# Constant bf16 products of TensorE in eight of its waits, in a fused chain of attentions and feed-forward layers

## The chip, the cores and the metric

The kernel runs on one core of a Trainium2 chip. The metric is the device time of one execution in microseconds (us). Engines are named as in the profile: PE (TensorE), PEld (its weight loads), DVE (VectorE), ACT (ScalarE), POOL (GpSimd), SP (SyncE, which issues the transfers).

## The reference

Sixteen sequences of 100 rows and 256 features pass through four layers in a row; a context of 361 rows for each sequence serves all of them. Everything is float32.

```
x = L0(x, ctx)   # x = ln(x + mha16(x, causal)); x = ln(x + mha16(x, ctx)); x = ln(x + ff_gelu(x))
x = L1(x, ctx)   # x += mha4(x, x); x += swiglu(x); x += mha4(x, ctx); x += swiglu(x)
x = L2(x, ctx)   # n = rms(x); gates from n; h_t = (1-gate) h + gate z_t + g_t h, over 100 steps
                 # x += h_seq + mha8(n Wq, ctx) + 0.1 v; x += ff_gelu(rms(x))
x = L3(ctx, x)   # tanh([x, softmax(x ctx') ctx] W + b) + x
```

## The kernel before

All sequences stay on the chip, features on partitions, in two chunks of 128 (DC = 2). The 1600 rows (16 batches of S = 100) are worked on in NG = 4 groups of N = 400 columns. The stages follow one another: attention s0 (self, L0), attention c0 (to the context), feed-forward f0, attention s1, feed-forward f1, attention c1, feed-forward f2, the gates of L2, attention c2 with the recurrence's 100 steps laid between its pieces, feed-forward ft, and L3.

**Order of work.** Each engine has a program of its own, and every engine works strictly in the order of its program. The order inside an attention is written out by hand as a string of tokens for each batch (ORDER): T is a round of score maxima for the next batch (`pe_tops`, `pe_four_tops`), X the transposition of these maxima (`pe_turn`, L563, "the turn"), R a round of scores for the probabilities (`pe_scores`, L589 and L593), P and p the products of probabilities and values (`pe_values`, L633), V and K the value and key projections, S a step of the recurrence, and F one step of a filler. The filler of a group (`pe_fill`) is a list of generators that advance together: the output projection and the norm of the group before (`pe_post`, with `pe_chain`), and the queries of the group after. What is left of it at the group's end is run through there. For c0 and c2:

```
"c0": "T0 T1 T2 P1 n0 n1 R0 R1 V0 R2 T3 R3 V1 T4 R4 R5 T5 F V2 T6 T7 F K0 X K1 p0 F",
"c2": "T0 S D R0 m0 F m1 S D P0 R1 T1 m2 S P1 m3 D T2 V0 m4 S R2 T3 F m5 D a0 m6 n0 S K0 m7 D V1 F n1 a1 S X K1 D V2 a2 n2 d s",
```

In s0 the filler is `pe_beside_s0`: three slots for each batch, twelve for a group, each with a few pieces: t transposes a chunk of the context (`pe_ctx`, L471), x and q, k prepare the next group, w, mu and var belong to the norm of the group before, and o is a step of `pe_open`, which in the last group begins attention c0 (queries, keys, then for each step a value projection and a round of maxima). Slot 9 of the last group, the first slot of batch 15, is "square t o t o o".

A feed-forward stage (`pe_feed`) does for each group eight up products and two down products of eight terms; after each it advances a filler (`pe_beside`). In f0 the filler of group 0 is the close of c0 (`pe_close`) and, three steps later, c0's last output projection with norm 2 of group 3 (`pe_post`, then `pe_chain` with more=1: mean, four steps, variance). For group 1 it begins with norm 3 of group 0.

**Norms.** A norm is a chain over engines: PE multiplies the sum of a column's values by a matrix of 1/256 (`pe_mean`), DVE centres (L1675), ACT squares (L1225), DVE adds the squares (L1693), PE takes their mean (`pe_var`), ACT takes the root (L1232 or L1237) and DVE the reciprocal where the root is a square root (L1700), and both scale (L1705, L1244). `pe_chain` issues PE's two parts; between them stand `3 + more` steps of the filler.

**Banks.** PE writes to eight banks of PSUM. Each use takes its bank from a `Ring`, which hands out a fixed list in turn; before it hands one out PE waits until the last reader of that bank is done, which stands in `freed`:

```
def take(self, pe, use, freed_by):
    b = self.banks[self.k % len(self.banks)]
    self.k += 1
    for i, point in enumerate(freed_by if self.width > 1 else [freed_by]):
        if b + i in freed:
            if due(freed[b + i]):
                pe.wait_ge(producer(freed[b + i]), at(freed[b + i]))
```

`wide` rings hand out pairs of banks for scores (0, 2 and for c0 also 4), `lin` rings single banks (c0: 6 and 7), `held` is bank 7 alone, where the context products of s0 are kept until DVE's L1604 has read them. `due` drops a wait that an earlier one of the same engine has covered already.

**PE's numbers.** A float32 product of two terms is recorded as four records, at L447 or L863 (`pe_down`). ONEB is a matrix of bf16 ones; it serves in `pe_scores`, and in `pe_ones` (L1041), which issues products that nobody reads at the kernel's start.

Of the kernel before, what the change touches and what calls it, by code (L numbers as in the profile page):

```python
# [14 lines left out]
B, S, C, D, FF = 16, 100, 361, 256, 1024  # L15
# [184 lines left out]
def build(nc, book, x_in, ctx_in, vec_in, const_in, src_in, w0_in, w1_in, w2_in, tw_in, out, spill):  # L200
    known = book.known
    with ExitStack() as ctx:
# [159 lines left out]
        ATT_WEIGHTS = {"s1": "w s1", "c1": "w c1", "c2": "w c2"}  # L362
        GAIN = {"n1": ("ln1_g", "ln1_b"), "n2": ("ln2_g", "ln2_b"), "n3": ("ln3_g", "ln3_b")}

        def tile_rows(t, i):
            return slice(ATT[t]["tile"] * i, ATT[t]["tile"] * (i + 1))

# [347 lines left out]
        def pe_chain(pe, n, g, ring, more=0):  # L715

            if n in GAIN:
                pe_mean(pe, n, g, ring)
            for _ in range(3 + more):
                yield  # L720
            pe_var(pe, n, g, ring)
            yield

# [22 lines left out]
        def pieces_beside(g):  # L746

            for b in range(g * GB, (g + 1) * GB):
                for slot in BESIDE_S0[b % GB]:
                    yield slot.split()  # L750
# [5 lines left out]
        def pe_beside_s0(pe, g):  # L756

            rows = context_rows(g)
            opening = pe_open(pe, "c0") if g + 1 == NG else iter(())
            for pieces in pieces_beside(g):  # L760
                for piece in pieces:
                    m = int(piece[-1]) if piece[-1].isdigit() else 0
                    if piece == "t":
                        pe_ctx(pe, *next(rows))
                    elif piece == "o":
                        next(opening, None)
                    elif piece[0] == "x" and g + 1 < NG:
                        pe_x(pe, g + 1, m, lin["s0"])
                    elif piece[0] in "qk" and g + 1 < NG:
                        for _ in pe_query(pe, "s0", g + 1, m, piece[0]):  # L770
                            pass
                    elif piece[0] == "w" and g:
                        for _ in pe_out(pe, "s0", g - 1, m, lin["s0"]):
                            pass
                    elif piece == "mu" and g:
                        pe_mean(pe, "n1", g - 1, lin["s0"])
                    elif piece == "var" and g:
                        pe_var(pe, "n1", g - 1, lin["s0"])
                yield
            for _ in opening:  # L780
                pass
# [16 lines left out]
        def pe_attention(pe, t, step):  # L798
            if t == "c2":
                lin[t] = Ring([4])  # L800
            for g in range(NG):
                fill = pe_fill(pe, t, g)
                for b in range(g * GB, (g + 1) * GB):
                    for kind, n in tokens(t, b):
                        if kind == "R":
                            if not ATT[t]["narrow"] or n % 2 == 0:
                                pe_scores(pe, t, b, n)
                        elif kind == "p":
                            pe_values(pe, t, b, n)
                        elif kind == "P" and b:  # L810
                            pe_values(pe, t, b - 1, n)
                        elif kind == "P" and t == "c0":
                            for c in (n,) if "P0" in ORDER[t] else range(DC):
                                pe_values(pe, "s0", B - 1, c)
                        elif kind == "T" and b + 1 < B:
                            if not ATT[t]["causal"]:
                                pe_tops(pe, t, b + 1, n)
                            elif n % 2 == 0:
                                pe_four_tops(pe, t, b + 1, n)
                        elif kind == "X" and b + 1 < B:  # L820
                            pe_turn(pe, t, b + 1)
                        elif kind == "V" and b + 1 < B:
                            pe_vals(pe, t, b + 1, n)
                        elif kind == "K" and b + 2 < B:
                            pe_keys(pe, t, b + 2, n)
                        elif kind == "F":
                            next(fill, None)
                        elif kind == "S":
                            next(step, None)
                if t == "c2" and g + 1 == NG:  # L830
                    fill = together(fill, later(CLOSE_AT, pe_close(pe, t)), later(LAST_AT, pe_post(pe, t, g, lin[t])))
                for _ in fill:
                    pass
# [78 lines left out]
        def pe_gates(pe):  # L912

            opening = pe_open(pe, "c2")
            if due("w z"):
                pe.wait_ge(producer("w z"), at("w z"))
            for g in range(NG):
                for c in range(DC):
                    if due(f"c2 in{g} {c}"):
                        pe.wait_ge(producer(f"c2 in{g} {c}"), at(f"c2 in{g} {c}"))  # L920
                for m in range(DC):
                    pe_products(pe, flow, f"z{g} {m}", f"z{g} {m} out", [(w("z", k, m * P, (m + 1) * P), XN[g][:, k, :]) for k in range(DC)])
                if g == 0:
                    pe_var(pe, "r1", NG - 1, lin[""])
                    if due("w c2"):
                        pe.wait_ge(producer("w c2"), at("w c2"))
                    pe_bias(pe, "o2", "awo", "abv")
                else:
                    pe_gate_downs(pe, g - 1)
                advance(opening, OPEN_AT[0][g])  # L930
            for g in range(NG):
                for m in range(DC):
                    pe_products(pe, flow, f"gz{g} {m}", f"gz{g} {m} out", [(w("gz", k, m * P, (m + 1) * P), seq("zs")[:, k, cols(g)]) for k in range(DC)])
                if g == 0:
                    pe_gate_downs(pe, NG - 1)
                advance(opening, OPEN_AT[1][g])
                if due(f"ga{g} out"):
                    pe.wait_ge(act_results, at(f"ga{g} out"))
                for m in range(DC):
                    for name, ww, rows in (("gA", "wg2", slice(0, 64)), ("gB", "gc2", slice(64, P))):  # L940
                        bk = flow.take(pe, f"{name}{g} {m}", f"{name}{g} {m} out")
                        nc.tensor.matmul(PS[:, bk, 0:N], WT[rows, WAT[ww] + m * P:WAT[ww] + (m + 1) * P], GH[rows, g, :],
                                         start=True, stop=True).then_inc(products_ready, mark("pe", f"{name}{g} {m}"))
                advance(opening, OPEN_AT[2][g])
            for _ in opening:
                pass

# [1409 lines left out]
```

## Time and profile before

| | |
|---|---|
| median of 3 timed runs | 1533.06 us (1532.91 to 1533.58) |
| profiled execution, its own time | 1533.99 us |
| its span, first to last instruction | 1532.3 us |
| DVE, ACT and POOL busy | 50%, 43% and 17% of the span |
| chain that ended last | PE 87%, DVE 6%, ACT 5% |
| c0's last batches | about 395 to 425 us of the span |
| f0 | about 422 to 530 us |
| end of the gates, start of c2 | about 1093 to 1100 us |
| end of c2, start of ft | about 1347 to 1366 us |

A timeline row gives the start and the duration of a group of like instructions, the engine and line, the tiles (out<-in), the shape and the count; in square brackets is the engine's idle time before it and what ended it. A windows row gives the busy time of each engine in a stretch, and the TensorE clock that was granted in it, as a share of full speed (2.4 GHz is 1.00, 1.2 GHz is 0.50).

### The profile page before, as it was taken

To read this page: it belongs to the slowest core of one execution; us is meant where nothing else is said; L and a number is where in the kernel's file an instruction comes from. 1 tells how busy PE (TensorE), PEld (TensorE's weight loads), DVE (VectorE), ACT (ScalarE), POOL (GpSimd) and SP (SyncE) were. 2 spreads that over 40 slices of the span, in tenths; PEclk is the share of its full clock that TensorE was granted. 3 is DMA by queue.
4 is the path that set the end of the run, shared out by engine and by line. 5 is a ranking of instruction groups with operands and counts; after the bars stand their busy time and mean duration, and the time that the engine had idled before them with its cause. 6 is when DMAs were issued, how large, how long until landed. Compare 5 with 4: busy or idle time off the path is not lost.

```text
span 1532.3 us, 28708 instructions
## 1 busy us (share of the span) xinstructions
PE 1459.3 (95%) x12202; PEld 939.0 (61%) x12202; DVE 759.5 (50%) x1591; ACT 651.7 (43%) x1394; POOL 261.4 (17%) x443
## 2 busy tenths in 40 slices
PE   9999899999899999999999999999899999989998
PEld 8665556565555566555677765554566667655576
DVE  1576767777633365211233332323777777852132
ACT  2665555656643432111334432224555454443244
POOL 1443200101000010000112210000245544500000
PEclk9999999999999999999999999999999999999999
DMA  4321000000000100000200000000000000020032
GB/s 164 106 61 40 11 29 2 2 2 1 2 28 1 62 22 1 21 0 0 83 1 1 1 1 28 0 1 7 28 2 2 2 2 2 2 81 0 0 99 62
DMA packets 19562, 36.85 MB, mean 24 GB/s; under 512 B 2058, under 2 KB 17386, under 8 KB 18282
## 3 DMA queue, kind: packets, MB, share of 16 engines
q1 hardware_dynamic: 19434, 35.01, 6.9%
q8 instruction: 96, 1.57, 0.4%
q14 instruction: 32, 0.26, 0.1%
HBM read 33.36 MB, written 1.64 MB: 23 GB/s over the span
## 4 chain that ended last, share of the span: by engine, by line
PE 87%; DVE 6%; ACT 5%; issue 1%; DVEq 0%; ACTq 0%
PE psum L447 40%; PE psum L863 11%; PE psum L497 8%; PE psum L593 6%; PE psum L633 6%; DVE maxima L1571 3%; PE psum L589 3%; ACT probs L1210 3%; PE psum L532 2%; PE psum L968 2%; PE psum L996 1%; PE psum L977 1%; PE psum L1009 1%; PE psum L549 1%; PE psum L563 1%
## 5 line engine op out<-in xcount | busy, mean ns | idle before, releaser
L1571 DVE TENSOR_REDUCE maxima<-psum 100x2 f32<-100x722 f32 (+3 forms) x332 | 245.9, 760 | 144.4 <-PE psum L532 119.1
L447 PE MATMUL psum<-x_resid,weights 128*128 128x400 f32 x832 | 295.8, 506 | 3.0 <-ACT probs L1210 1.7
L447 PEld LDWEIGHTS psum<-x_resid,weights 128*128 128x128 f32 x832 | 157.4, 192 | 119.6 <-issue 5.8
L1210 ACT ACTIVATE probs<-psum 128x800 f32<-128x800 f32 (+3 forms) x224 | 168.0, 787 | 100.0 <-PE psum L593 99.8
L863 PE MATMUL psum<-weights 128*128 128x400 f32 x512 | 174.8, 499 | 0.7 <-DVE maxima L1571 0.7
L447 PE MATMUL psum<-weights,ctx_t 128*128 128x256 f32 (+1 forms) x576 | 157.4, 397 | 3.1 <-ACT ctx_t L1132 2.4
L863 PEld LDWEIGHTS psum<-weights 128*128 128x128 f32 x512 | 97.2, 190 | 75.1 <-DVE maxima L1571 0.8
L497 PE MATMUL psum<-ctx_t,weights 128*128 128x361 f32 x384 | 135.3, 478 | 1.6 <-DVE weights L1846 0.8
L447 PEld LDWEIGHTS psum<-weights,ctx_t 128*128 128x128 f32 (+1 forms) x576 | 99.8, 186 | 44.1 <-issue 10.7
L1132 ACT ACTIVATE weights<-psum 128x400 f32<-128x400 f32 (+2 forms) x80 | 37.9, 475 | 205.5 <-PE psum L447 205.4
L633 PE MATMUL psum<-probs,values 128*32 128x100 f32 (+5 forms) x3328 | 113.4, 255 | 0.9 <-DVE q_then_o L1629 0.3
L1181 ACT ACTIVATE values<-psum 128x256 f32<-128x256 f32 (+2 forms) x176 | 67.7, 385 | 109.2 <-PE psum L447 74.2
L2075 POOL TENSOR_TENSOR q_masked_bf<-q_then_o,ones 128x200 bf16<-128x200 f32 x48 | 25.2, 528 | 502.0 <-ACT q_then_o L1132 431.8
L1846 DVE TENSOR_TENSOR weights<-psum,weights 128x400 f32<-128x400 f32 x64 | 36.8, 574 | 134.9 <-PE psum L447 118.6
L633 PEld LDWEIGHTS psum<-probs,values 128*32 128x32 f32 (+5 forms) x3328 | 86.4, 115 | 24.3 <-issue 16.3
L593 PE MATMUL psum<-q_masked,keys 32*128 32x200 f32 (+4 forms) x1408 | 96.3, 332 | 0.0
L497 PEld LDWEIGHTS psum<-ctx_t,weights 128*128 128x128 f32 x384 | 68.9, 193 | 34.4 <-issue 6.1
L1132 ACT ACTIVATE weights<-psum,vectors 128x400 f32<-128x400 f32 x80 | 45.9, 592 | 96.1 <-PE psum L447 95.0
L593 PEld LDWEIGHTS psum<-q_masked,keys 32*128 32x128 f32 (+4 forms) x1408 | 79.2, 179 | 0.0
L2109 POOL TENSOR_TENSOR staged<-probs 128x400 f32<-128x400 f32 x46 | 47.4, 1030 | 145.6 <-ACT probs L1210 145.6
L532 PE MATMUL psum<-keys_bf,q_masked_bf 32*100 32x361 bf16 (+1 forms) x448 | 66.3, 348 | 3.8 <-ACT probs L1132 1.6
L1642 DVE TENSOR_TENSOR x_resid<-psum,x_resid 128x400 f32<-128x400 f32 x32 | 18.4, 575 | 103.7 <-PE psum L863 78.3
(168 smaller groups left out, 2076.0 us busy)
## 6 DMA issues: line engine op xcount, KB each, us to landing
weights<-in_w SPq DMA_DIRECT2D x2, 3072.0 KB, 9.6
staged<-in_ctx SPq DMA_DIRECT2D x32, 128.0 KB, 2.2
values<-in_ctx SPq DMA_DIRECT2D x32, 128.0 KB, 2.2
weights<-in_w SPq DMA_DIRECT2D x3, 1024.0 KB, 4.8
weights<-in_src SPq DMA_DIRECT2D x1, 2368.0 KB, 14.0
weights<-in_w SPq DMA_DIRECT2D x1, 2048.0 KB, 7.9
weights<-in_tw SPq DMA_DIRECT2D x2, 1024.0 KB, 5.1
staged<-in_ctx SPq DMA_DIRECT2D x16, 105.0 KB, 2.2
```

What stands on the lines that cost most here:

```text
L447: i = nc.tensor.matmul(PS[0:rows, bk, 0:n], lhs, rhs, start=k == 0, stop=k == len(terms) - 1)
L497: i = nc.tensor.matmul(PS[:, bk + m, 0:C], w(WN[t][1], c, m * P, (m + 1) * P), CT[:, b, c, :], start=c == 0, stop=c == DC - 1)
L532: i = nc.tensor.matmul(PS[0:S, bk + d, 0:C], queries_bf(t, b, i0 + d, c, e), keys_bf(t, b, i0 + d, c, e), start=True, stop=True)
L589: nc.tensor.matmul(PS[0:kn, bk, 0:len(of) * n], ONEB[rows, 0:kn], maxima.unsqueeze(2).broadcast_to([a["tile"], c1 - c0, chunks, n]), start ...
L593: i = nc.tensor.matmul(PS[0:kn, bk, m * n:(m + 1) * n], keys_of(t, b, i0 + d, c, a["keys"][kc][0], kn), queries_of(t, b, i0 + d, c), start ...
L633: mm = nc.tensor.matmul(PS[head_rows(t, i, e), bk, o:o + S], lhs, probs_of(t, b, i, c, kc, kn, e), start=kc == 0, stop=kc == lastk)
L863: i = nc.tensor.matmul(PS[:, bk, 0:N], w(wd, k, m * P, (m + 1) * P), hidden[:, k, :], start=k == 0, stop=k == 7)
L1132: nc.scalar.activation(out, PS[0:rows, bank(use), 0:n], func, **kw).then_inc(act_results, mark("act", point or f"{use} out"))
L1181: nc.scalar.activation(dst, src, ACT.Copy).then_inc(act_results, mark("act", f"{use} out"))
L1210: nc.scalar.activation(PT[0:kn, k % PROBS_KEPT, :, 0:n], PS[0:kn, bk:bk + 2, 0:n], ACT.Exp).then_inc(act_results, mark("act", f"{t} p{b} { ...
L1571: nc.vector.reduce_max(top, src, AX).then_inc(dve_results, mark("dve", f"{t} m{b} {j}"))
L2109: nc.gpsimd.tensor_tensor(to[:, :, c0:c1, :], parts[:, :, :, 0, :], parts[:, :, :, 1, :], ALU.add).then_inc(pool_results, mark("pool", f"{ ...
```

## The change

A helper `pe_keep_warm` looks up the bank that a ring would hand out next, without taking it, waits until that bank's last reader is done, and issues n products of ONEB with a 384-column view of ONEB into it. Nobody reads them, they signal nothing, and the ring isn't advanced, so that the next real use takes the same bank. It is called at eight places: in the last group of s0, slot 9, before the first step of c0's opening (6 products, bank 7); in c0 before the turn for batch 15 (6) and, in batch 15, before the scores of rounds 2 and 4 (3 each); before the variance of norm 2 of the last group (4); at the end of the gates (6, bank 7) and in c2's first batch before the scores of round 1 (4, bank 7); and before the variance of L2's second RMS norm of group 0, at the end of c2 (10).

```
@@ -361,6 +361,15 @@
         OBIAS = {"s0": "d_so", "c0": "d_co", "c2": "d_o2"}
         ATT_WEIGHTS = {"s1": "w s1", "c1": "w c1", "c2": "w c2"}
         GAIN = {"n1": ("ln1_g", "ln1_b"), "n2": ("ln2_g", "ln2_b"), "n3": ("ln3_g", "ln3_b")}
+
+        def pe_keep_warm(pe, ring, n):
+
+            bk = ring.banks[ring.k % len(ring.banks)]
+            if bk in freed:
+                if due(freed[bk]):
+                    pe.wait_ge(producer(freed[bk]), at(freed[bk]))
+            for k in range(n):
+                nc.tensor.matmul(PS[:, bk, 0:3 * P], ONEB[:, :], ONEB[:, :].unsqueeze(1).broadcast_to([P, 3, P]), start=k == 0, stop=k == n - 1)
 
         def tile_rows(t, i):
             return slice(ATT[t]["tile"] * i, ATT[t]["tile"] * (i + 1))
@@ -718,6 +727,10 @@
                 pe_mean(pe, n, g, ring)
             for _ in range(3 + more):
                 yield
+            if (n, g) == ("r2", 0):
+                pe_keep_warm(pe, wide["c2"], 10)
+            elif (n, g) == ("n2", NG - 1):
+                pe_keep_warm(pe, ring, 4)
             pe_var(pe, n, g, ring)
             yield
 
@@ -757,9 +770,11 @@
 
             rows = context_rows(g)
             opening = pe_open(pe, "c0") if g + 1 == NG else iter(())
-            for pieces in pieces_beside(g):
-                for piece in pieces:
+            for slot, pieces in enumerate(pieces_beside(g)):
+                for n, piece in enumerate(pieces):
                     m = int(piece[-1]) if piece[-1].isdigit() else 0
+                    if (g, slot, n) == (NG - 1, 9, 2):
+                        pe_keep_warm(pe, held, 6)
                     if piece == "t":
                         pe_ctx(pe, *next(rows))
                     elif piece == "o":
@@ -803,6 +818,10 @@
                 for b in range(g * GB, (g + 1) * GB):
                     for kind, n in tokens(t, b):
                         if kind == "R":
+                            if (t, b) == ("c0", B - 1) and n in (2, 4):
+                                pe_keep_warm(pe, wide[t], 3)
+                            elif (t, b, n) == ("c2", 0, 1):
+                                pe_keep_warm(pe, held, 4)
                             if not ATT[t]["narrow"] or n % 2 == 0:
                                 pe_scores(pe, t, b, n)
                         elif kind == "p":
@@ -818,6 +837,8 @@
                             elif n % 2 == 0:
                                 pe_four_tops(pe, t, b + 1, n)
                         elif kind == "X" and b + 1 < B:
+                            if (t, b) == ("c0", B - 2):
+                                pe_keep_warm(pe, lin[t], 6)
                             pe_turn(pe, t, b + 1)
                         elif kind == "V" and b + 1 < B:
                             pe_vals(pe, t, b + 1, n)
@@ -942,6 +963,7 @@
                         nc.tensor.matmul(PS[:, bk, 0:N], WT[rows, WAT[ww] + m * P:WAT[ww] + (m + 1) * P], GH[rows, g, :],
                                          start=True, stop=True).then_inc(products_ready, mark("pe", f"{name}{g} {m}"))
                 advance(opening, OPEN_AT[2][g])
+            pe_keep_warm(pe, held, 6)
             for _ in opening:
                 pass
 
```

## Rows read from the trace of the kernel before

**Rows 1.** Page, part 1, busy time and share; cores view, granted clock
```profile
PE 1459.3 (95%) x12202; PEld 939.0 (61%) x12202; DVE 759.5 (50%) x1591; ACT 651.7 (43%) x1394; POOL 261.4 (17%) x443
...
core 0: 1532.3 us, clock 0.991
```

**Rows 2.** Windows: stretch, its length, busy time of engines, granted clock, DMA
```profile
138.60:141.90 3.30, 3.30 (x9) 1.84 (x8) 1.60 (x2) 0.94 (x2) 1.09 (x2) 0.50 0.39 109
...
165.90:172.60 6.70, 6.62 (x18) 4.08 (x19) 1.82 (x2) 1.27 (x4) 1.56 (x2) 0.50 0.00 0
...
411.70:415.00 3.30, 3.30 (x60) 2.59 (x52) 0.75 (x4) 0.88 (x3) 0.00 (x0) 0.50 0.00 0
...
418.50:421.80 3.30, 3.30 (x64) 2.59 (x59) 0.00 (x0) 1.78 (x3) 0.00 (x0) 0.50 0.02 5
...
459.50:462.70 3.20, 3.20 (x7) 1.55 (x6) 2.26 (x1) 3.16 (x5) 0.00 (x0) 0.50 0.00 0
...
1357.20:1360.40 3.20, 3.20 (x6) 1.64 (x5) 0.00 (x0) 1.81 (x2) 0.00 (x0) 0.50 0.71 202
```

**Rows 3.** Timeline, attention s0 to c0: start, duration, instructions, wait before them
```profile
163.54 0.41 DVE L1604 SCALAR_TENSOR_TENSOR second_heads<-psum,constants,second_heads 128x200 f32<-128x200 f32 x1
...
165.98 2.08 PE L447 MATMUL psum<-weights,ctx_t 128*128 128x256 f32 x4 [2.41 <-ACT ctx_t L1132]
```

**Rows 4.** Timeline, last two batches of c0
```profile
407.50 0.60 ACT L1232 ACTIVATE t<-psum,eps 128x400 f32<-128x400 f32 x1
...
410.04 0.30 PE L563 MATMUL psum<-constants,maxima 100*128 100x100 f32 x1 [1.82 <-DVE maxima L1571]
...
410.28 3.05 PE L633 MATMUL psum<-probs,values 128*32 128x100 f32 x96
...
416.05 0.38 PE L589 MATMUL psum<-max_rows,ones_bf 32*105 32x400 bf16 x4 [0.93 <-ACT probs L1210]
...
418.13 0.35 PE L589 MATMUL psum<-max_rows,ones_bf 32*128 32x400 bf16 x4 [1.02 <-ACT probs L1210]
...
419.68 2.23 PE L633 MATMUL psum<-probs,values 128*32 128x100 f32 x48
```

**Rows 5.** Timeline, the same kinds of products at a granted clock of 1.00
```profile
147.38 0.84 PE L549 MATMUL psum<-scan_state,ident_bf 100*100 100x400 bf16 x4
...
396.80 1.24 PE L633 MATMUL psum<-probs,values 128*32 128x100 f32 x48
...
403.42 1.13 PE L447 MATMUL psum<-weights,ctx_t 128*128 128x256 f32 x4
...
430.03 1.51 PE L447 MATMUL psum<-x_resid,weights 128*128 128x400 f32 x4
```

**Rows 6.** Timeline, feed-forward f0, groups 0 and 1
```profile
448.17 0.83 PE L447 MATMUL psum<-t,ones_mean 128*128 128x400 f32 x2
...
449.04 0.59 ACT L1237 ACTIVATE t<-psum,eps 128x400 f32<-128x400 f32 x1 [8.68 <-PE psum L447]
...
449.67 2.65 DVE L1700 RECIPROCAL t<-t 128x400 f32<-128x400 f32 x1
...
457.64 0.57 DVE L1693 TENSOR_TENSOR t<-t 128x400 f32<-128x400 f32 x1 [3.26 <-ACT t L1225]
...
458.27 0.94 PE L447 MATMUL psum<-t,ones_mean 128*128 128x400 f32 x2 [1.88 <-DVE t L1693]
```

**Rows 7.** Timeline, gates of the recurrent layer to attention c2
```profile
1096.88 0.35 PE L532 MATMUL psum<-keys_bf,q_masked_bf 32*100 32x361 bf16 x2 [1.61 <-ACT probs L1132]
...
1099.93 0.34 PE L589 MATMUL psum<-max_rows,ones_bf 64*128 64x400 bf16 x2 [1.29 <-DVE maxima L1571]
```

**Rows 8.** Timeline, attention c2 to feed-forward ft
```profile
1356.16 0.94 PE L447 MATMUL psum<-t,ones_mean 128*128 128x400 f32 x2 [2.41 <-DVE t L1693]
...
1356.94 2.71 PE L447 MATMUL psum<-q_then_o,weights 128*128 128x400 f32 x4
...
1361.52 0.64 DVE L1640 SCALAR_TENSOR_TENSOR x_resid<-psum,vectors,x_resid 128x400 f32<-128x400 f32 x1 [5.41 <-PE psum L447]
```

More of the change, by code:

```diff
@@ L363, in build, with pe_keep_warm @@
         GAIN = {"n1": ("ln1_g", "ln1_b"), "n2": ("ln2_g", "ln2_b"), "n3": ("ln3_g", "ln3_b")}
+        def pe_keep_warm(pe, ring, n):
+            bk = ring.banks[ring.k % len(ring.banks)]
+            if bk in freed:
+                if due(freed[bk]):
+                    pe.wait_ge(producer(freed[bk]), at(freed[bk]))
+            for k in range(n):
+                nc.tensor.matmul(PS[:, bk, 0:3 * P], ONEB[:, :], ONEB[:, :].unsqueeze(1).broadcast_to([P, 3, P]), start=k == 0, stop=k == n - 1)
         def tile_rows(t, i):
@@ L720, in pe_chain @@
                 yield
+            if (n, g) == ("r2", 0):
+                pe_keep_warm(pe, wide["c2"], 10)
+            elif (n, g) == ("n2", NG - 1):
+                pe_keep_warm(pe, ring, 4)
             pe_var(pe, n, g, ring)
@@ L759, in pe_beside_s0 @@
             opening = pe_open(pe, "c0") if g + 1 == NG else iter(())
-            for pieces in pieces_beside(g):
-                for piece in pieces:
+            for slot, pieces in enumerate(pieces_beside(g)):
+                for n, piece in enumerate(pieces):
                     m = int(piece[-1]) if piece[-1].isdigit() else 0
+                    if (g, slot, n) == (NG - 1, 9, 2):
+                        pe_keep_warm(pe, held, 6)
                     if piece == "t":
@@ L805, in pe_attention @@
                         if kind == "R":
+                            if (t, b) == ("c0", B - 1) and n in (2, 4):
+                                pe_keep_warm(pe, wide[t], 3)
+                            elif (t, b, n) == ("c2", 0, 1):
+                                pe_keep_warm(pe, held, 4)
                             if not ATT[t]["narrow"] or n % 2 == 0:
@@ L820, in pe_attention @@
                         elif kind == "X" and b + 1 < B:
+                            if (t, b) == ("c0", B - 2):
+                                pe_keep_warm(pe, lin[t], 6)
                             pe_turn(pe, t, b + 1)
@@ L944, in pe_gates @@
                 advance(opening, OPEN_AT[2][g])
+            pe_keep_warm(pe, held, 6)
             for _ in opening:
```

## The prediction

> **What bounds the kernel now.** I read the page first: TensorE (PE) is busy 95% of the span of 1532.3 us [rows 1], so PE work shortened on its path is time gained, nearly one for one. The cores view gives a mean granted clock of 0.991 [rows 1]. As the clock has two levels, 1.0 (2.4 GHz) and 0.5 (1.2 GHz), 0.009 below full is 0.018 of the span at half clock, some 27 us. The windows view shows where: six of these stretches stand in [rows 2], each at 0.50 with PE busy throughout. They are places where PE works at half speed with nobody else in its way.
>
> The timeline then shows what PE did before each fall. Ahead of 165.9 it waited 2.41 us for a copy of the context [rows 3]; ahead of 411.7 it waited 1.82 us for maxima, and ahead of 418.5 twice, 0.93 and 1.02 us, for probabilities [rows 4]; ahead of 459.5 1.88 us for the layer norm [rows 6]; ahead of 1357.2 2.41 us for the RMS norm [rows 8]. The waits at the gates, 1.61 and 1.29 us [rows 7], were followed by no fall. So the reader should see a pair each time: a wait of PE, then a stretch at half clock that begins shortly after it. The wait itself costs what the other engines need; the stretch is what can be had.
>
> What half clock costs is seen on the same products at both levels. Four records of the value projection take 2.08 us [rows 3] against 1.13 [rows 5]; 48 small context products 2.23 [rows 4] against 1.24 [rows 5]; four of a projection 2.71 [rows 8] against 1.51 [rows 5]. That is 44 to 46% less each, and a little more once the fixed tail that every group's duration includes is taken off: I use 47% of the busy time in a stretch.
>
> **The change part by part.** It removes and moves nothing. It adds eight calls of one helper with 10, 4, 6, 3, 3, 4, 6 and 6 products, 42 in all, each with its weight load, 384 columns in bf16, and before each call a wait for the bank that the products write. No DMA, no other engine. The price of one product is bounded by the four bf16 products of 400 columns, 0.84 us with their tail [rows 5]: 0.84/4 = 0.21 at most; 0.17 if the tail (some 0.17) is taken off. I take 0.18.
>
> *End of s0, 6 products.* They go between the context transposes and the first opening products of c0. Their bank, 7, still holds the context of batch 14 until the DVE instruction at 163.54 ends, 163.95 [rows 3]. So they run from about 164.0 to 165.1 and the next real product stands at 165.98: 0.9 us of cover, cost 0. Behind the new wait only the opening is queued, which waits longer anyway. The uncovered rest is two pieces, 0.4 and 0.9 us. The fall at 165.9 should go: 6.62 us busy [rows 2] x 0.47 = 3.1. What follows (maxima, masks, roots) takes its input from PE, so the gain stays.
>
> *End of c0, 6 + 3 + 3 products.* The first six take 1.1 us ahead of the turn that waits 1.82; their bank was freed by ACT's root, at 408.10 [rows 4], before PE had finished, at 410.04 - 1.82 = 408.22. The threes, 0.54 each, stand in the waits of 0.93 and 1.02; the helper waits for the first of the four banks that the scores need, and it is the last one that ends these waits. Cost 0. The fall at 411.7: 3.30 x 0.47 = 1.55; I take 1.5, as the many small products of 410.28 [rows 4] are partly bound by issue. The fall at 418.5: 3.30 x 0.47 = 1.6 with rounding. The probabilities of ACT start when PE's scores end, so both propagate.
>
> *f0, 4 products before the last variance of norm 2.* Counted out by the steps of the fill, this variance is the record at 448.17, and it shows no wait at all [rows 6]. The four stand on the path: 4 x 0.18 = 0.7. Nor are they made up for: behind this variance lie the root on ACT at 449.04, the reciprocal on DVE at 449.67, and by centring and squares the sum at 457.64, for which PE waits at 458.27 [rows 6]. The whole chain shifts, the wait of 1.88 stays as long, and nothing stands in it. +0.7 (0.65 to 0.85), and the fall at 459.5 isn't touched.
>
> *Gates to c2, 6 + 4 products.* 1.1 us into a wait of 1.61, 0.7 into 1.29 [rows 7]; bank 7 was left free by c1. No fall followed these, so 0 on both sides.
>
> *c2 to ft, 10 products.* 1.8 us into the wait of 2.41 [rows 8]; the bank was freed by the last probabilities, long before. They end near 1355.6, 0.5 us before the variance. The fall at 1357.2 goes: 3.20 x 0.47 = 1.5, and the stretch is a little longer than my window: 1.6. The DVE addition at 1361.52 waits for PE [rows 8], so the tail behind it follows.
>
> **The sum.** -3.1 - 1.5 - 1.6 - 1.6 + 0.7 = -7.1 us. The profiled execution took 1533.99 us, 1.7 more than its span; the median of the three timed runs is 0.93 lower. I take the difference from the median: 1533.06 - 7.1 = 1526.0. A measurement of this kernel can tell about 0.2%, 3 us, from no change.
>
> The fall at 459.5 is the open term. It is worth 3.20 x 0.47 = 1.5, to 1.7. Falls don't follow every wait of this size (after the 1.61 none), and their start lies at varying distance behind it, so where a wait lies in time seems to count, and everything there moves by 5.5 us. I give it about four chances in ten to vanish.
>
> **The rivals.**
>
> *Forecast, and f0's fall misses as well.* -7.1 - 1.6: 1524.4. For it: the shift. Against: nothing is added in that wait.
>
> *Half of it.* Falls aren't strictly tied to waits: the one at 138.6 [rows 2] stays, and if they depend on position, a shifted kernel meets some that it missed before, as after the waits of [rows 7] or in c0's early batches, and the three timed runs may have had fewer falls than the profiled one. Then two of the four gains count, the average -3.9 + 0.7: 1529.9. Against: the three times lie within 0.67 us, less than half of what one fall costs, so the falls look much the same from run to run. The Trainium skill, "TensorE: Matmul & The Clock Gate", Part 1, speaks for this rival: it says that the moment at which the clock changes isn't tied to the kernel's start and that the count of slow products varies from run to run.
>
> *The products don't hold the clock.* If the falls come from something other than these waits, or products of constants don't count, all falls stay and f0's four products are left: +0.7, 1533.8, no change. For it: no row of before shows a filled wait. Against: all five falls of these passages have their wait just before, and PE busy in between waits never falls in the long dense stretches of the feed-forwards. A rule speaks for it: the same page of the Trainium skill, "Why this matters for your kernels", asks only that idle gaps between bursts stay shorter than a length which no wait here reaches. By it, none of these waits would make the clock fall and the time would be 1533.8; the trace disagrees, with falls after 1.82 to 2.41 us.
>
> *Slower: the products outlast their waits.* At half clock one costs 0.18 x 2.08/1.13 = 0.33. If the clock is low when they are issued, ten need 3.3 us in 2.41 (+0.9), six 2.0 in 1.82 (+0.2), the threes 1.0 each in 0.93 and 1.02 (+0.1), six 2.0 in 1.61 (+0.4), four 1.3 in 1.29, f0's four +1.3, and s0's six end at 166.0: +2.9 in sum. With one later fall lengthened (+1.6) 1537.6. It decides once a product costs more than 0.24 in the longest series. Against: PE reaches each of these waits at a clock of 1.00, and the falls begin only behind them.
>
> **How the numbers follow.** Forecast alone (1525.0 to 1527.2) 0.42; with f0's fall gone 0.26; half of it 0.18; no hold 0.09; slower 0.05. The range that leaves out 2 in 10 reaches from 1523.5 to 1530.3: its lower end takes the 1524.4 with the bounds of the prices, its upper end the middle of the half case. Faster by over 0.2% (below 1530.0): 0.42 + 0.26 + some two thirds of 0.18 = 0.80. Same: the rest of it and the no-hold case, 0.15. Slower: 0.05.
>
> **What would show it.** In the profile after: a mean clock of about 0.994 to 0.996; stretches at 0.50 gone behind the passages of [rows 3], [rows 4] and [rows 8], still there at 138.6 and perhaps in f0; the waits of PE there as small remainders, with the same releasers and the products at the time of the old wait; context products x96 in about 2.5 instead of 3.05; the variance in f0 preceded by 0.7 us of constants and its successor waiting 1.88 as before; DVE, ACT and POOL busy as before. Wrong would be: a releaser that is the bank's (DVE L1604 in s0) with the opening later than now; falls that begin although the wait is filled; new stretches at half clock elsewhere; or a PE wait that takes up a saving, above all in c0's opening, where DVE's maxima come next.

## The result and the profile after

The change takes 1526.66 us (median of 6 runs, 1525.87 to 1530.15) against 1533.19 (6 runs, 1532.91 to 1533.58) on the same chip: ratio 0.996, 95% interval 0.9951 to 0.997, so 6.5 us or 0.4% faster; forecast was 1526.0. The profiled execution took 1528.18, with a span of 1526.4. The six runs of the change lie 4.3 us apart; those of the kernels below lie between 1.8 and 7.2 us apart, 29 runs of the kernel before 8.9. Much of that goes with the granted clock: the slowest of the six, 1530.15, has a mean clock of 0.994, the others 0.996 to 0.997.

The page after, busy time of the engines, then the cores view, answering to [rows 1]:

```profile
PE 1459.4 (96%) x12244; PEld 937.9 (61%) x12244; DVE 759.3 (50%) x1591; ACT 652.1 (43%) x1394; POOL 261.4 (17%) x443
```

```profile
core 0: 1526.4 us, clock 0.997
```

PE is as busy as before, 1459.4 us, though 42 products of 0.163 us (6.8 us) came in: as much real work got shorter. The mean clock rose from 0.991 to 0.997, a little above the forecast 0.994 to 0.996.

The windows view after (stretch, its length, busy time of PE, PEld, DVE, ACT, POOL, then the granted clock, DMA share and GB/s), at the places of [rows 2] and at the three falls that are left:

```profile
55.10:58.40 3.30, 3.30 (x25) 2.23 (x18) 2.46 (x5) 2.21 (x4) 0.94 (x2) 0.50 0.00 0
...
140.50:143.70 3.20, 3.07 (x6) 1.63 (x7) 1.03 (x2) 0.44 (x2) 0.53 (x1) 0.50 0.42 116
...
167.40:172.00 4.60, 4.59 (x24) 2.89 (x25) 2.00 (x3) 1.63 (x4) 1.48 (x2) 1.00 0.00 0
...
408.60:412.70 4.10, 3.82 (x120) 2.97 (x119) 2.03 (x7) 2.92 (x6) 0.00 (x0) 1.00 0.02 4
...
414.90:418.20 3.30, 2.72 (x70) 2.07 (x67) 0.00 (x0) 2.09 (x3) 0.00 (x0) 1.00 0.02 5
...
455.40:459.30 3.90, 3.90 (x13) 2.23 (x12) 2.55 (x1) 3.67 (x5) 0.00 (x0) 1.00 0.00 0
...
1157.60:1160.90 3.30, 2.96 (x50) 2.61 (x52) 2.07 (x9) 0.97 (x3) 0.91 (x4) 0.50 0.01 2
...
1352.80:1356.00 3.20, 2.85 (x9) 1.33 (x7) 0.31 (x1) 1.88 (x2) 0.00 (x0) 1.00 0.82 242
```

The opening of c0 (167.4), c0's end (408.6 and 414.9), f0 (455.4) and the head of ft (1352.8) ran at 1.00, where [rows 2] had 0.50. What is left at 0.50 stands at 55.1 and 140.5 in s0 and at 1157.6 in c2, none of them behind a filled wait; the first and the last are new. One fall of before, at 39.6 in s0, is gone as well (1.00 at 39.6 to 42.9 after), ahead of every new product, so its absence isn't the work of a filled wait. A last stretch at half clock stands in the final microseconds of every profile, where PE is done; it is left out here and below.

The passages in the timeline after. End of s0, answering to [rows 3]:

```profile
165.44 1.15 PE L372 MATMUL psum<-ones_bf 128*128 128x384 bf16 x6 [0.44 <-DVE second_heads L1626]
...
167.41 1.13 PE L456 MATMUL psum<-weights,ctx_t 128*128 128x256 f32 x4 [0.82 <-ACT ctx_t L1154]
```

The products begin when the bank comes free (the wait of 0.44 for DVE's L1626, which is L1604 of before) and are through 0.82 before the opening; that ends on the same releaser as ever. What a fall was worth is read from the shift, how much later or earlier the same instruction stands in the profile after. The opening moved from 165.98 to 167.41, +1.43, all of it ahead of the first new product: 1.0 arises in the first 7 us of the kernel, where the first four products take 2.08 us in place of 1.26, the missing fall at 39.6 takes off 1.3 and the new one at 55 adds 1.6. The variance 7 us later moved from 173.37 to 171.72. The difference of the two shifts, 3.1, is the fall behind the filled wait.

End of c0, answering to [rows 4]:

```profile
406.47 1.15 PE L372 MATMUL psum<-ones_bf 128*128 128x384 bf16 x6
...
408.35 0.31 PE L572 MATMUL psum<-constants,maxima 100*128 100x100 f32 x1 [0.73 <-DVE maxima L1593]
...
408.58 2.28 PE L642 MATMUL psum<-probs,values 128*32 128x100 f32 x96
...
411.76 0.66 PE L372 MATMUL psum<-ones_bf 128*128 128x384 bf16 x3
...
412.76 0.38 PE L598 MATMUL psum<-max_rows,ones_bf 32*105 32x400 bf16 x4 [0.34 <-ACT probs L1232]
...
413.75 0.66 PE L372 MATMUL psum<-ones_bf 128*128 128x384 bf16 x3
...
414.75 0.35 PE L598 MATMUL psum<-max_rows,ones_bf 32*128 32x400 bf16 x4 [0.34 <-ACT probs L1232]
...
415.70 1.24 PE L642 MATMUL psum<-probs,values 128*32 128x100 f32 x48
...
415.82 1.56 ACT L1232 ACTIVATE probs<-psum 128x800 f32<-128x800 f32 x2 [0.40 <-PE psum L602]
...
417.52 1.58 PE L456 MATMUL psum<-x_resid,weights 128*128 128x400 f32 x4 [0.58 <-ACT probs L1232]
```

The wait ahead of the turn shrank from 1.82 to 0.73, those ahead of the scores from 0.93 and 1.02 to 0.34 each, with the same releasers. The 96 context products take 2.28 in place of 3.05 (forecast 2.5), the 48 take 1.24 in place of 2.23. And the last row is new: before f0's first up product PE waits 0.58 us for ACT's probabilities.

f0, answering to [rows 6]:

```profile
444.47 0.83 PE L456 MATMUL psum<-t,ones_mean 128*128 128x400 f32 x2
...
454.58 0.94 PE L456 MATMUL psum<-t,ones_mean 128*128 128x400 f32 x2 [1.88 <-DVE t L1715]
```

The variance of norm 2 still has no wait, and the one of norm 3 still waits 1.88. End of c2, answering to [rows 8]:

```profile
1349.55 1.80 PE L372 MATMUL psum<-ones_bf 128*128 128x384 bf16 x10
...
1352.03 0.94 PE L456 MATMUL psum<-t,ones_mean 128*128 128x400 f32 x2 [0.68 <-DVE t L1715]
...
1352.81 1.51 PE L456 MATMUL psum<-q_then_o,weights 128*128 128x400 f32 x4
```

### The profile page after: what moved, and what is told of

It is laid out like the page before. It is cut to its first block, busy times and chain, and to the rows that moved or that the text cites. A ratio compares the mean times of both kernels' runs of the same rounds, so it can differ in the third digit from the quotient of the medians.

```text
span 1526.4 us, 28790 instructions
## 1 busy us (share of the span) xinstructions
PE 1459.4 (96%) x12244; PEld 937.9 (61%) x12244; DVE 759.3 (50%) x1591; ACT 652.1 (43%) x1394; POOL 261.4 (17%) x443
## 4 chain that ended last, share of the span: by engine, by line
PE 86%; DVE 6%; ACT 6%; issue 1%; DMA 0%; SPq 0%; DVEq 0%; ACTq 0%
PE psum L456 39%; PE psum L884 11%; PE psum L506 8%; PE psum L602 6%; PE psum L642 6%; DVE maxima L1593 3%; ACT probs L1232 3%; PE psum L598 3%; PE psum L541 2%; PE psum L990 2%; PE psum L1018 1%; PE psum L999 1%; PE psum L1031 1%; PE psum L558 1%; PE psum L572 1%
## 5 line engine op out<-in xcount | busy, mean ns | idle before, releaser
L1232 ACT ACTIVATE probs<-psum 128x800 f32<-128x800 f32 (+3 forms) x224 | 168.1, 788 | 100.3 <-PE psum L602 100.2
```

The source lines that it names most:

```text
L1232: nc.scalar.activation(PT[0:kn, k % PROBS_KEPT, :, 0:n], PS[0:kn, bk:bk + 2, 0:n], ACT.Exp).then_inc(act_results, mark("act", f"{t} p{b} { ...
```

## The experiments

Twelve kernels ran in three sets, each beside the kernel before on its chip. The expectations stand as they were recorded. Line numbers shift by up to 26 against those of before (L1210 of before, ACT's probabilities, is L1232 in the change).

**1. Without f0's four products.**

```
-            elif (n, g) == ("n2", NG - 1):
-                pe_keep_warm(pe, ring, 4)
```

> The change without the four products ahead of f0's last norm-2 variance. Theory (these four stand on the path and shield nothing): the variance comes 0.65 us earlier (4 x 0.16, the products' spacing in the profile after), the wait of 1.88 us ahead of norm 3's variance stays, and the time is 1526.0, about 0.65 below the change. Rival (the four keep the clock up in f0, where the fall of before was absent after): the fall behind the wait of 1.88 us is back and the time is 1526.66 - 0.65 + 1.7 = 1527.7.

1528.05 us (5 runs, 1525.54 to 1529.22) against 1534.52 before, ratio 0.9962 (0.995 to 0.9975). The median settles nothing at this spread. Its profile does settle the rival: no fall in f0 without the four, so they weren't what kept the clock up there, and the variance stands 0.6 us earlier against the instructions ahead of it. This execution has a fall at 27.6 us, seen in no other profile and worth 1.7; the one at 55, worth 1.6, is missing from it.

**2. f0's products moved to where PE waits.**

```
+            elif (n, g) == ("n3", 0):
+                pe_keep_warm(pe, ring, 6)
```

> The products of f0 moved from the variance of norm 2 to the variance of norm 3 of group 0, which waits 1.88 us, and six in place of four. Theory: six products (1.0 us) vanish in the wait, of which 0.7 to 0.9 us are left, no fall behind it, 1526.0. Rival (the wait's end depends on PE itself, so that work in it delays the variance): wait gone but variance no earlier than in the change, 1526.7.

1526.49 (5 runs, 1524.7 to 1527.56) against 1534.52, ratio 0.9952 (0.994 to 0.9965). As the theory had it: the wait ahead of norm 3's variance takes the six (0.90 of it is left) and the variance stands as far behind norm 2's as before, 10.10 us. The time lies between the 1526.0 of the theory and the 1526.7 of the rival and decides nothing.

**3. The same products, 16 columns wide.**

```
-nc.tensor.matmul(PS[:, bk, 0:3 * P], ONEB[:, :], ONEB[:, :].unsqueeze(1).broadcast_to([P, 3, P]), ...)
+nc.tensor.matmul(PS[:, bk, 0:16], ONEB[:, :], ONEB[:, 0:16], ...)
```

> All 42 products kept with their waits for banks, but of 16 columns in place of 384. Theory (PE must be kept at work for the length of the wait): the falls of before are back behind the waits of s0-c0, c0, f0 and c2-ft, and the time is that of before plus f0's four short products, 1533.2 to 1533.6. Rival (an instruction in the wait is enough, however short): the falls stay away and the time is 1526.1, the change's less what the four cost in f0.

1532.83 (11 runs, 1530.78 to 1534.64) against 1534.52, ratio 0.9996 (0.9987 to 1.0005): nothing left of the gain that can be told (the medians lie 1.7 us apart, but the interval of the ratio contains 1). The timeline at the end of s0 and at the second fall of c0's end:

```profile
165.06 0.31 PE L372 MATMUL psum<-ones_bf 128*128 128x16 bf16 x6 [0.44 <-DVE second_heads L1626]
...
167.03 2.07 PE L456 MATMUL psum<-weights,ctx_t 128*128 128x256 f32 x4 [1.66 <-ACT ctx_t L1154]
...
417.60 2.21 PE L642 MATMUL psum<-probs,values 128*32 128x100 f32 x48
```

Six thin products last 0.31 us in all, the wait is 1.66, and behind it the value projection is back at 2.07 us, the 48 context products at 2.21. So an instruction in the wait isn't enough to hold the clock; it takes PE's work. But the theory had all falls back, and they are not: of c0's two only the second is (416.3), and the end of c2 shows none:

```profile
1353.31 0.41 PE L372 MATMUL psum<-ones_bf 128*128 128x16 bf16 x10
...
1355.78 0.94 PE L456 MATMUL psum<-t,ones_mean 128*128 128x400 f32 x2 [2.07 <-DVE t L1715]
...
1356.56 1.51 PE L456 MATMUL psum<-q_then_o,weights 128*128 128x400 f32 x4
```

A wait of 2.07, and projections of 1.51 behind it. An empty wait makes a fall likely, not certain.

**4. More waits filled, the gates' left out.** The series at the gates and in c2's first batch removed, f0's moved as in 2, and two new ones in s0, as recorded:

```
-                            if (t, b) == ("c0", B - 2):
+                            if (t, b) in (("c0", B - 2), ("s0", 0)):
                                 pe_keep_warm(pe, lin[t], 6)
...
+                                if b == B - GB:
+                                    pe_keep_warm(pe, lin[t], 6)
                                 pe_four_tops(pe, t, b + 1, n)
```

> The change with f0's products moved to the wait of 1.88 us (six), those at the gates and in c2's first batch left out, and six each in two waits that it left empty: s0's first turn (1.98 us) and s0's thirteenth batch ahead of the maxima for the fourteenth (2.12 us, a fall behind it both before and after). Theory: falls behind these waits go, -0.65 - 1.6 (139 us) - 1.2 (55 us, of the profile after): 1523.2 to 1524.4. Rival (the clock falls where it happens to, and what is saved at one place falls elsewhere): 1526.0 to 1527.

1528.7 (7 runs, 1527.25 to 1531.68) against 1534.52, ratio 0.9971 (0.9961 to 0.9982): slower than theory and than the rival. The timeline names two causes, at the turns of s0 and at the start of c2:

```profile
45.81 1.14 PE L372 MATMUL psum<-ones_bf 128*128 128x384 bf16 x6
...
46.78 0.25 PE L572 MATMUL psum<-constants,maxima 100*128 100x100 f32 x1
...
54.20 0.31 PE L572 MATMUL psum<-constants,maxima 100*128 100x100 f32 x1 [1.98 <-DVE maxima L1592]
...
54.44 1.56 PE L642 MATMUL psum<-probs,values 100*32 100x100 f32 x32
...
1090.07 0.35 PE L541 MATMUL psum<-keys_bf,q_masked_bf 32*100 32x361 bf16 x2 [1.61 <-ACT probs L1153]
...
1093.11 0.52 PE L598 MATMUL psum<-max_rows,ones_bf 64*128 64x400 bf16 x2 [1.29 <-DVE maxima L1592]
...
1096.50 2.08 PE L456 MATMUL psum<-weights,ctx_t 128*128 128x256 f32 x4
```

The first is a mistake of placing. The turn issued in batch 0 is the one at 46.78, which waited for nothing; the turn with the wait is issued in batch 1 (54.20, still 1.98), and behind it the clock falls (the context products at 54.44 take 1.56 where the same group takes 0.89 at a clock of 1.00). So six products stood on the path, and the wait stayed empty. The second is news: with the gates' products gone, 6.8 us at half clock began at 1092.1, inside the wait of 1.29 that follows the one of 1.61 (four value products at 1096.50 take 2.08). I had put these ten products down as worth nothing.

**5. The change again, on the chip of the next three.**

> The change itself, unaltered, beside the next three on one chip, since falls of the clock lie elsewhere from run to run. Theory (what the change gives doesn't hang on the chip): 6 to 7 us below the kernel before of the same chip, and in its profile no fall behind the five filled passages; falls may stand behind s0's waits near 52 and 137 us, in f0 near 455 us and in c2. Rival (the first result was luck of position): 3 us or less below.

1527.16 (5 runs, 1526.6 to 1530.02) against 1532.76, ratio 0.9969 (0.9957 to 0.9981): 5.6 us, a little under what was expected. Its profile has falls at 54.9 and 140.2 only.

**6. All three further waits filled, the gates' kept.** As 4 with `("s0", 1)` for `("s0", 0)`, and nothing taken out but f0's four.

> The change with f0's four products replaced by six in the wait of 1.88 us, and six more each in two waits that it left empty: ahead of s0's second turn (1.98 us) and, in its thirteenth batch, ahead of the maxima for the fourteenth (2.12 us). The products at the gates and in c2 stay. Theory: 0.65 us less work on the path, and no falls behind these three waits, each of which has one in about half of the profiles so far at 1.3 to 1.7 us: 2.5 to 3.5 us below the change on the same chip. Rival (what is saved at one place falls elsewhere): within 0.7 us of the change.

1524.41 (5 runs, 1523.36 to 1525.91) against 1532.76, ratio 0.9945 (0.9933 to 0.9957); 2.75 below the change, and all five runs below the lowest of the change. About 0.65 of that should be f0's four products, which are no longer on the path. The three waits in its timeline:

```profile
52.26 1.15 PE L372 MATMUL psum<-ones_bf 128*128 128x384 bf16 x6
...
54.31 0.30 PE L572 MATMUL psum<-constants,maxima 100*128 100x100 f32 x1 [0.90 <-DVE maxima L1595]
...
135.09 1.14 PE L372 MATMUL psum<-ones_bf 128*128 128x384 bf16 x6
...
137.37 0.85 PE L558 MATMUL psum<-scan_state,ident_bf 100*100 100x400 bf16 x4 [1.14 <-ACT probs L1234]
...
449.42 1.14 PE L372 MATMUL psum<-ones_bf 128*128 128x384 bf16 x6
...
451.46 0.94 PE L456 MATMUL psum<-t,ones_mean 128*128 128x400 f32 x2 [0.90 <-DVE t L1717]
```

1.98, 2.12 and 1.88 have become 0.90, 1.14 and 0.90, and no fall follows. One is left in this profile, at 39.4 us.

**7. The change without the gates' ten products.**

```
-                            elif (t, b, n) == ("c2", 0, 1):
-                                pe_keep_warm(pe, held, 4)
...
-            pe_keep_warm(pe, held, 6)
```

> The change without the ten products at the end of the gates and in c2's first batch. Theory (the waits there, 1.61 and 1.29 us one behind the other, make the clock fall in some executions and not in others, as the run with more filled waits showed at 1092 us and the profile of before did not): 0 to 2 us above the change on the same chip, its runs spread wider. Rival (these two waits are too short to matter, the fall in that run had another cause): same time as the change within 0.3 us and no fall there.

1528.46 (10 runs, 1525.59 to 1532.03) against 1532.76; 1.3 above the change by the medians, with runs from lower than any of the change's to 2 us above the highest. Its profile has no fall at the gates. The rival expected no fall there and the same time; the difference of 1.3 isn't clear of the spread, so the two can't be told apart: open.

**8. Twice the products.** `n = 2 * n` in the helper.

> Every series of the change twice as long (84 products). Theory (0.163 us each, free until the wait is used up): s0's twelve take 1.96 us in the 1.97 between the bank's release and the opening, 0; the turn's twelve 1.96 in 1.9, +0.1; c0's sixes 0.98 in 1.0 each, +0.1; f0's eight on the path, +0.65; the gates' twelve 1.96 in 1.7, +0.3; c2's eight 1.3 in 1.45, 0; the twenty at the end 3.3 in 2.5, +0.8: 1.9 to 2.1 us above the change. Rival (products in a wait aren't free, through the queue or the bank): +3 us or more. Rival (longer series hold the clock better): below the change plus 1.5.

1528.36 (7 runs, 1526.15 to 1529.96), 1.2 above the change, less than the 1.9 to 2.1 of the theory and as low as the second rival's. The medians can't decide between them at this spread. But the profile has the same falls as run 5's, so the terms can be read there: from 60 us to the end of c2 everything moved back by 1.9. End of s0, and end of c2:

```profile
165.32 2.12 PE L373 MATMUL psum<-ones_bf 128*128 128x384 bf16 x12 [0.44 <-DVE second_heads L1627]
...
167.29 1.13 PE L457 MATMUL psum<-weights,ctx_t 128*128 128x256 f32 x4
...
1349.38 3.42 PE L373 MATMUL psum<-ones_bf 128*128 128x384 bf16 x20
...
1352.64 0.84 PE L457 MATMUL psum<-t,ones_mean 128*128 128x400 f32 x2
```

Twelve products fill s0's wait to the last 0.1 us (165.32 + 1.96 = 167.28) and the opening comes when it came. The twenty reach beyond theirs: the variance comes 3.26 after their start, against 2.48 with ten, +0.8. f0's eight added 0.65. The price of a product is 0.163 us, and it is free until the wait is used up. In the profile, then, the sum comes out as the theory had it. The first rival is out; and no fall is missing against run 5, so nothing speaks for longer series holding the clock better.

**9 to 11. One passage at a time.** Of the change only the calls named.

> Of the change the six products at the end of s0 alone. Theory (each passage gives its own share): no fall near 166 us, the falls of c0's end, f0 and c2-ft as in the kernel before; as that fall lasted 3.4 us in one profile and 6.8 in another, 1.2 to 3.1 us below the kernel before on the same chip. Rival (a filled wait only moves the fall on): a fall in the opening of c0 a little later, and less than 0.7 us gained.

1531.11 (11 runs, 1529.8 to 1534.78) against 1533.4, ratio 0.9984 (0.9974 to 0.9994): -2.3 us. No fall in c0's opening; those of c0's end at 408.0 and 414.8 and f0's at 455.8 are there. The wait at the end of c2 is empty again, and no fall follows it.

> Of the change the 6 + 3 + 3 products at the end of c0 alone. Theory: no falls between 405 and 425 us, 1.0 to 2.5 us below the kernel before (the change's profile gained 1.6 and 1.0 there, and not every execution has both falls); a new wait of 0.6 us for ACT's probabilities ahead of f0's first up product wherever the second fall is gone. Rival: nothing gained, since ACT's probabilities set the pace there anyway.

1531.23 (11 runs, 1529.19 to 1532.51), ratio 0.9985 (0.9977 to 0.9994): -2.2 us. The falls of s0's end (165.7), f0 and c2's end (1353.5) are there, c0's are not, and the wait of 0.58 for the probabilities is.

> Of the change the ten products ahead of the variance at the end of c2 alone. Theory: no fall near 1357 us and 0.9 to 1.7 us below the kernel before (1.7 where it falls there, which the run with thin products did not). Rival: DVE's reciprocal sets the pace of the tail, less than 0.5 us.

1532.81 (12 runs, 1528.23 to 1535.44), ratio 0.9996 (0.9986 to 1.0007): -0.6 us, not to be told from nothing, and between the theory and its rival. Together the three make -5.1 us, and with the 0.65 that f0's four products cost -4.4, against -5.6 and -6.5 for the change in its two comparisons. Each of the three is uncertain by about 1.5 us, so whether the passages add up can't be told; what is missing would fit f0's fall, which all three profiles have (455.8, 455.8, 458.2) and no profile of the change. Run 11's profile has a fall at 178.3 too, which no other has, behind waits of only 0.26 and 0.28 us. It also shows c0's end with its waits empty and no fall:

```profile
411.44 0.31 PE L572 MATMUL psum<-constants,maxima 100*128 100x100 f32 x1 [1.82 <-DVE maxima L1582]
...
411.68 2.28 PE L642 MATMUL psum<-probs,values 128*32 128x100 f32 x96
...
417.93 0.35 PE L598 MATMUL psum<-max_rows,ones_bf 32*128 32x400 bf16 x4 [1.03 <-ACT probs L1221]
```

The waits are 1.82 and 1.03 as in [rows 4], the 96 products take 2.28.

**12. Run 6 and two more waits in c2.**

```
                                 pe_tops(pe, t, b + 1, n)
+                                if t == "c2" and b in (2, 4) and n == 0:
+                                    pe_keep_warm(pe, lin["c2 fill"], 4)
```

> The run with more filled waits and the gates' products kept, and four products more in each of two waits of 1.02 us in c2 (its third and fifth batch, after the first maxima), behind which three of the first six profiles of changed kernels have a fall. Theory: those falls go, 0 to 1.3 us below the run without them (1524.4 on another chip), 8.5 to 9.5 us below the kernel before of this chip. Rival (small bf16 products of the recurrence, not the waits, let the clock fall, and the four delay a step of the recurrence): falls there stay, same time or 0.7 us more.

1524.16 (5 runs, 1522.81 to 1524.56) against 1533.4, ratio 0.9941 (0.993 to 0.9953): 9.2 us below the kernel before, inside the forecast. It stands beside run 6 on another chip, and the two can't be told apart (ratios 0.9941 and 0.9945 with overlapping intervals). The step of the recurrence isn't delayed:

```profile
1119.73 0.82 PE L372 MATMUL psum<-ones_bf 128*128 128x384 bf16 x4
...
1121.10 0.47 PE L994 MATMUL psum<-h_parts,values 128*128 128x48 bf16 x12 [0.50 <-DVE h_parts L1977]
```

0.50 of the 1.02 is left, and no fall is found near 1125 or 1155. But run 6, with both waits empty, had none there either, so the run doesn't show what the eight products are worth.

**All fourteen profiles together.** For each wait, in how many profiles a fall began in it or shortly behind it. Thin products count as empty. In the kernel before, the list holds every wait of PE over 1.5 us. Three shorter ones that aren't in it, 1.26, 1.43 and 1.32 us at 24.7, 104.8 and 530.8 us, were empty in all fourteen profiles, with one fall behind them in 42 cases (27.6, run 1).

| wait of PE | empty: falls of profiles | filled: falls of profiles |
|---|---|---|
| end of s0, 2.41 | 4 of 4 | 0 of 10 |
| end of c0, 1.82, 0.93, 1.02 | 3 of 4 | 0 of 10 |
| end of c2, 2.41 | 2 of 4 | 0 of 10 |
| f0, norm 3, 1.88 | 5 of 10 | 0 of 4 |
| s0, 13th batch, 2.12 | 11 of 11 | 0 of 3 |
| s0, second turn, 1.98 | 7 of 12 | 0 of 2 |
| gates and c2, 1.61, 1.29 | 1 of 7 | 0 of 7 |
| c2, 3rd and 5th batch, 1.02 | 7 of 13 | 0 of 1 |

40 falls in 65 empty cases, none in 47 filled ones. The rows don't weigh the same. The end of s0, the end of c0 and s0's 13th batch carry the finding: 18 of 19 empty, 0 of 23 filled. The end of c2 leans the same way, 2 of 4 against 0 of 10. The rows of the gates, of c2's batches and of s0's second turn couldn't be told from chance by themselves, and the f0 row shows nothing of filling. Its five falls are those of before and of runs 3, 9, 10 and 11, in which at least one of the three passages stands empty; in the five profiles that have all three filled and this wait empty (the change, 1, 5, 7 and 8) there is none, and the four filled profiles are of that kind too. Why the fall stays away there is open.

## Why the prediction was right

It was right in the sign, in the mechanism and, but for one term, in the sizes of what it counted; that the time came out within 0.7 us is partly luck, as the last rows show. The steps, each measured as the change in shift between two places of the two profiles:

| step | forecast | measured |
|---|---|---|
| end of s0 | -3.1 | -3.1 (165.98 to 167.41, then 173.37 to 171.72) |
| c0, first fall | -1.5 | -1.6 (shift -1.69 at the turn, -3.29 at 412.76) |
| c0, second fall | -1.6 | -1.0 (shift -4.32 at 417.52) |
| f0's four products | +0.7 | +0.6 (shift -3.70 at 444.47) |
| fall in f0 | 0 (four in ten: -1.6) | -1.7 (458.27 to 454.58, 464.76 to 459.38) |
| gates, c2's first batch | 0 | 0 here; run 4 says not always |
| end of c2 | -1.6 | -1.7 (1356.16 to 1352.03, 1366.08 to 1360.25) |
| elsewhere | 0 | +1.4 ahead of s0's end (kernel's start +1.0, fall at 39.6 gone -1.3, new at 55 +1.6), +1.3 in c2 (new at 1157) |

The sum over the forecast's own terms is -6.8 against -7.1. What it didn't count is no smaller than its terms: f0's fall, -1.7, and +2.7 elsewhere. Together that is only +1.0, and the span came out 5.9 shorter, the medians 6.5. The forecast stood on f0's fall staying, at six chances in ten; it was absent from all five profiles of the change and its closest relatives (the table's f0 row). The missing 0.6 of c0's second fall is a mis-sized term: I said that ACT's probabilities start when PE's scores end, "so both propagate". They do start then, but ACT's last two instructions take 1.56 us (415.82 to 417.38), and f0's first up product, which PE at half clock never reached before they were done, now waits 0.58 for them. PE got faster than its partner.

**Work in the wait holds the clock.** The forecast had only pairs of a wait and a fall to go by. The table now has filled waits beside empty ones, run 3 shows that the same instructions with 16 columns don't do it (2.07 us behind s0's wait, as before), and run 8 that more of them than fit only cost time. The rival that the products don't hold the clock is out. With it goes the rule of the Trainium skill, "TensorE: Matmul & The Clock Gate", "Why this matters for your kernels", which asks only for idle gaps below a length that no wait here reaches: the traces disagree, as behind gaps of 1.8 to 2.4 us the clock fell in most profiles.

**Position counts too.** The rival "half of it" was half right. Its cause is there: the same wait falls in one execution and not in another (the table's middle column, run 11's c0), new falls stood at 55 and 1157 us, and the timed runs of the change spread over 4.3 us. By that the gain of one passage is an average, and the end of c2 gave 0.6 alone where its fall is worth 1.7. Its size was not: in five of the table's eight rows an empty wait falls more often than not. I argued against it from three times within 0.67 us; 17 runs of the kernel before on the next chip lay between 1531.57 and 1536.89. On the first chip six runs still lay within 0.67 us; so a narrow set of times on one chip doesn't say that the falls are fixed. With what Part 1 of the same page of the Trainium skill says, that the number of slow products varies from run to run, these runs agree.

**f0's four.** That they stand on the path was right (0.6, and no effect on the fall, run 1). Moved 10 us on, six of them cost nothing (run 2). That they hold the clock there isn't shown, as the change has no fall behind that wait even when it is empty.

The mechanism for a slower kernel never set in: nothing outlasted its wait. Run 8, built to make it do so, gives its price: ten products more at the end of c2 put the variance 0.8 us back, once the 0.68 us that was left of the wait is used up.

Open are the worth of the gates' ten (run 4 has the fall, run 7 has not), and the falls at 38.4 to 39.6 us in six profiles, where PE shows busy throughout, with the single ones at 27.6 (run 1, behind a wait of 1.26) and 178.3 (run 11); nothing was tried there.

## What to carry to other kernels

Where PE waits 1 to 2.5 us between dense stretches and runs at half clock behind it, fill the wait with wide bf16 products of a constant, as many as fit at 0.163 us each behind the bank's release; a product too many costs its price, and so does one placed ahead of an instruction that doesn't wait. Place them by the wait in the timeline, not by the stage, and check in the profile after that the old releaser still ends it. Where single falls come and go between executions, judge a placing by many runs or many profiles; three times and one profile can't show it. And before a forecast is called exact, set what it didn't count beside what it did: here +2.7 and -1.7 us stood behind a forecast that was off by 0.7.

## What the runs showed of the hardware that I had not expected

Behind a wait of 1.02 us, followed by a second of 0.5, the clock fell in 7 of 13 profiles (in c2's third or fifth batch), while 1.61 and 1.29 close together had a fall in one of 7. So the length of the wait alone doesn't rank the places. And PE may show busy all the time and still lose its clock: ahead of the fall at 39.6 us in the kernel before it had 3.30 us of work in 3.30 us, some 1.3 us of it (an estimate from the timeline's rows) products of one column (windows view and timeline of before, the stretch ahead of that fall):

```profile
36.20:39.50 3.30, 3.30 (x42) 2.90 (x42) 1.08 (x6) 1.69 (x4) 0.00 (x0) 1.00 0.00 0
...
39.60:42.90 3.30, 3.30 (x14) 2.57 (x15) 0.00 (x0) 2.68 (x6) 2.26 (x3) 0.50 0.92 343
...
35.79 1.42 PE L447 MATMUL psum<-vectors,weights 128*128 128x1 f32 x12
```

So a busy PE on the page is no sign that its clock is safe. Whether the one-column products have a part in this fall was not tried.
